# Expert weights in two sets, bias pieces paced by TensorE, the last batch's output begun by halves, and the start's splits in buffers of their own

### What is the reference?

```python
def ffn(x):                      # B, N, D, H, E = 4, 1024, 128, 16, 8
    x = x + msa(layernorm(x, ln1_w, ln1_b), w_qkv, w_proj)         # 16 heads of 8, no bias
    y = layernorm(x, ln2_w, ln2_b)
    logits = y @ gate_w + gate_b                                   # one expert of 8 for each token
    one_hot = jax.nn.one_hot(jnp.argmax(logits, -1), E)
    h = jax.nn.gelu(jnp.einsum('td,edh->teh', y, w1), approximate=True)
    return x + jnp.einsum('te,ted->td', one_hot, jnp.einsum('teh,ehd->ted', h, w2))

x = x + 0.5 * ffn(norm(x))
x = x + attn(norm(x))            # the same attention, with a relative position bias on the scores
x = x + 0.5 * ffn(norm(x))
```

### Which lines change?

1. **Weights in two sets.** `w1` and `w2` exist twice, and trip k of all (`trip_index`) uses set k modulo 2. Trips 0 and 1 of a set have their weights loaded at +13 to +16 after `route_step`, later trips two trips ahead. The first tokens are loaded at `first - 4`, and a trip's results are stored ahead of the next `load_w2`. [...]
2. **Paced pieces.** In steps 0 to 171 SP waits at every step until TensorE has made that step's first scores.
3. **The last batch.** Its first half's output moves from step 771 to 764 and its second from 779 to 771; the second has functions of its own, in which GpSimd prepares z before the projection and VectorE adds and normalizes. Routing follows at 781 instead of 789, the first trip at 807 instead of 815. The final store is made in two halves.
4. **The start.** The second half's split goes into buffers inside `probs`; memsets of `row_max`, the bank and two `k_staged` come first on VectorE, the third `k_staged` goes to GpSimd, and `pe_bias` waits for the bank's memset alone.

```diff
@@
 def output_step(n, b, h):
+    if (n, b, h) in LAST:
+        return STEPS - 4 + 7 * h
     return 8 * (WINDOWS * (n * B + b + 1) + h) + 3
@@
 def route_step(n, b):
+    if (n, b, 1) in LAST:
+        return output_step(n, b, 1) + 10
@@
+    def split_tiles(n, b, h):
+        if project_index[n, b, h] != 1:
+            return all_parts, qk
+        return probs[:, 0:3, :].bitcast(BF16).rearrange("p s (t c) -> p s t c", t=2), probs[:, 4:6, :]
@@
     def load_w1(sp, n, b, trip):
-        at = set_index[n, b]
-        sp.wait_ge(routed, at + 1)
-        if at or trip:
-            before = (n, b, trip - 1) if trip else (*SETS[at - 1], TRIPS - 1)
-            sp.wait_ge(taken, seat[("m_hidden", *before, SLOTS - 1)] + 1)
+        done = trip_index(n, b, trip)
+        sp.wait_ge(routed, set_index[n, b] + 1)
+        if done >= 2:
+            sp.wait_ge(taken, seat[("m_hidden", *trip_key(done - 2), SLOTS - 1)] + 1)
@@
     def sp_between(sp, step):
+        cutting = any(-1 - CUT_LOADS <= step - s < 15 for s in NEAR_STEPS)
+        if cutting or step // 8 * len(QUIET) < QUADS * (CUTS + STRIP_CUTS):
+            sp.wait_ge(scored, seat["exp", step // UNIT_STEPS, step % UNIT_STEPS * 4] + 1)
@@
-            if step == first - 2:
+            for trip in range(2):
+                if step == route_step(n, b) + 13 + 2 * trip:
+                    load_w1(sp, n, b, trip)
+                if step == route_step(n, b) + 14 + 2 * trip:
+                    load_w2(sp, n, b, trip)
+            if step == first - 4:
                 load_tokens(sp, n, b, 0)
-                load_w1(sp, n, b, 0)
-                load_w2(sp, n, b, 0)
@@
+    def pool_begin_last(pool, n, b, h):
+        first = group_tiles(b, h).start
+        pool.wait_ge(o_normed, ffn_index[n, b, h])
+        for t in range(4):
+            last = pool.tensor_scalar(z[:, t, :], k.x[:, first + t, :], mv[:, first + t, 0:1],
+                                      rstd[:, first + t:first + t + 1], op0=ALU.subtract, op1=ALU.mult)
+        last.then_inc(last_begun, 1)
+    def pool_end_last(pool, n, b, h):
+        x = k.x[:, group_tiles(b, h), :]
+        pool.wait_ge(o_stats, ffn_index[n, b, h] + 1)
+        link(pool, pool.tensor_scalar(moved_var[:, :], z_mv[:, :, 1], EPS, None, op0=ALU.add))
+        pool.tensor_tensor(z_rstd[:, :], moved_var[:, :], k.minus_half[:, :], op=ALU.pow).then_inc(last_scaled, 1)
+        link(pool, pool.tensor_scalar(attended[:, :, :], z[:, :, :], 0.5, None, op0=ALU.mult))
+        link(pool, pool.tensor_tensor(x, x, attended[:, :, :], op=ALU.add))
@@
+    def dve_add_last(dve, n, b, h):
+        dve.wait_ge(last_begun, 1)
+        dve.wait_ge(taken, seat["o_project", n, b, h] + 1)
+        dve.tensor_tensor(z[:, :, :], z[:, :, :], attended[:, :, :], op=ALU.add).then_inc(o_added, 1)
+    def dve_norm_last(dve, n, b, h):
+        dve.wait_ge(last_scaled, 1)
...
+        for t in range(4):
+            last = dve.tensor_scalar(zn[:, h * 4 + t, :], z[:, t, :], z_mv[:, t, 0:1], z_rstd[:, t:t + 1],
+                                     op0=ALU.subtract, op1=ALU.mult)
@@
-    nc = bacc.Bacc("TRN2", target_bir_lowering=False, num_devices=1)
+    nc = bacc.Bacc("TRN2", target_bir_lowering=False, num_devices=1, dynamic_dma_scratch_size=4096)
```

127 lines of the change are left out of this document (80 added, 47 removed).

### What did one profiled run look like?

The page is one execution under the profiler, slowest core; times in us unless marked ns, Lnnn a source line. Parts: engine busy times, 40 slices in busy tenths (PEclk is TensorE's granted clock), DMA queues, the critical chain, the costliest instruction groups (busy, mean ns, idle before and its releaser), DMA issues.

```text
span 2692.2 us, 63549 instructions
## 1 busy us (share of the span) xinstructions
PE 2393.4 (89%) x24940; PEld 947.9 (35%) x24940; DVE 1966.4 (73%) x3256; ACT 2023.6 (75%) x3724; POOL 807.2 (30%) x1087
## 2 busy tenths in 40 slices
PE   3899987888998999999999999999998998998824
PEld 1232323323533543443333333332223432533524
DVE  6988993687588579668888888898987697597000
ACT  1688875777788778777777777888988887888711
POOL 1353432443243151224333113114121033043051
PEclk7899998989999999999999999999999999999957
DMA  4333245534324542643533423211103304303324
GB/s 110 98 109 111 64 118 157 141 86 114 104 61 99 168 141 89 174 129 96 150 104 97 141 81 104 61 26 38 50 17 86 105 14 104 104 14 75 99 54 132
DMA packets 259826, 257.55 MB, mean 96 GB/s; under 512 B 48860, under 2 KB 216604, under 8 KB 255400
## 3 DMA queue, kind: packets, MB, share of 16 engines
q1 hardware_dynamic: 248264, 245.10, 31.5%
q0 software_dynamic: 11264, 8.40, 1.8%
HBM read 189.54 MB, written 76.15 MB: 99 GB/s over the span
## 4 chain that ended last, share of the span: by engine, by line
PE 54%; DVE 16%; ACT 7%; issue 7%; DMA 6%; SPq 6%; POOL 3%; POOLq 0%; DVEq 0%; ACTq 0%
PE psum L905 18%; DVE maxes L1209 12%; PE psum L832 10%; PE psum L867 8%; PE psum L888 4%; ACT probs L1092 4%; PE psum L1040 4%; DMA neg_max<-max_parts 3%; PE psum L1029 3%; PE psum L848 2%; SPq L468 2%; PE psum L956 2%; ACT L1092 2%; DMA q_staged<-neg_max 1%; DVE biased L1214 1%
## 5 line engine op out<-in xcount | busy, mean ns | idle before, releaser
L1092 ACT ACTIVATE probs<-psum 128x512 f32<-128x512 f32 x3072 | 1659.5, 598 | 320.3 <-PE psum L867 182.3
L1209 DVE TENSOR_REDUCE maxes<-psum 128x2 f32<-128x1024 f32 x1216 | 1435.4, 1218 | 394.6 <-PE psum L832 392.2
L905 PE MATMUL psum<-probs,v_ones 128*9 128x256 f32 (+1 forms) x11520 | 947.5, 401 | 0.0
L867 PE MATMUL psum<-q_staged,k_staged 51*128 51x512 bf16 (+1 forms) x3072 | 638.9, 384 | 62.5 <-ACT probs L1092 41.0
L832 PE MATMUL psum<-k_staged,q_staged 48*128 48x512 bf16 x3072 | 612.8, 395 | 78.9 <-DVE maxes L1209 50.0
L1214 DVE CUSTOM_DVE_ANT_0 biased<-psum,strips 128x512 bf16<-128x512 f32 x640 | 413.0, 687 | 113.7 <-PE psum L832 101.4
L644 POOL CAST max_parts<-max_turned 128x32 bf16<-128x32 f32 x96 | 20.1, 209 | 1318.9 <-DVE max_turned L1252 1318.9
L832 PEld LDWEIGHTS psum<-k_staged,q_staged 48*128 48x128 bf16 x3072 | 147.8, 93 | 725.2 <-DVE maxes L1209 364.2
L867 PEld LDWEIGHTS psum<-q_staged,k_staged 51*128 51x128 bf16 (+1 forms) x3072 | 258.5, 95 | 216.3 <-ACT probs L1092 96.6
L905 PEld LDWEIGHTS psum<-probs,v_ones 128*9 128x9 f32 x11520 | 171.1, 88 | 395.5 <-issue 282.5
L1029 PE MATMUL psum<-m_yt,m_w 128*128 128x128 f32 x960 | 133.7, 303 | 22.7 <-DMA m_w<-in_w 22.3
(11 more groups left out here) (143 smaller groups left out, 1571.7 us busy)
## 6 DMA issues: line engine op xcount, KB each, us to landing
m_w<-in_w SPq DMA_DIRECT2D x240, 256.0 KB, 3.4
near<-bias_near SPq DMA_DIRECT2D x16, 1920.0 KB, 9.7
q_staged<-q_parts SPq DMA_DIRECT2D x96, 192.0 KB
k_staged<-k_parts SPq DMA_DIRECT2D x96, 192.0 KB
strips<-bias_strips SPq DMA_DIRECT2D x16, 1152.0 KB, 5.6
q_parts<-p_part SPq DMA_DIRECT2D x24, 384.0 KB, 3.2
k_parts<-p_part SPq DMA_DIRECT2D x24, 384.0 KB, 3.8
bias_cuts<-bias_window SPq DMA_DIRECT2D x64, 120.0 KB
```

The source lines that it names most:

```text
L867: mm_ = pe.matmul(bank[:, :], k.kst[p][rows_, j // 2, kt * P:(kt + 1) * P], k.qst[p][rows_, j // 2, half * HALF:(half + 1) * HALF], start= ...
L905: last = pe.matmul(heads_bank[32 * j:32 * j + VC, columns], k.v[:, batch_of(u) * KT + kt, u % QUADS * 4 + j, :], probs[:, step % 3 * 4 + j ...
L1092: act.activation(probs[:, step % 3 * 4 + e % 4, :], bank[:, :], ACT.Exp).then_inc(taken, 1)
L1209: dve.reduce_max(maxes[u % 2][:, half, 2 * i:2 * i + 2, t, chunk], slot, AX.X).then_inc(drained, 1)
```

### How long did it take before?

| | us |
|---|---|
| median of 3 runs | 2681.46 (2679.43 to 2685.08) |
| profiled execution, its own time | 2694.05 |
| its span | 2692.2 |
| span: before the first exponential | 84.7 |
| span: 768 attention steps | 2457.4 |
| span: after the last exponential | 150.1 |
| busy: PE, ACT, DVE, POOL | 2393.4, 2023.6, 1966.4, 807.2 |

### What was expected?

TensorE, ScalarE and VectorE were taken to share the bound in attention, leaving DMA waits and the serial start and end to gain. Terms summed to 74.4, some 75 us, off the 2681.46 us median: 2606 us, range 2584 to 2636.

### What happened to the run time?

Change in run time: -2.2%.

| | before | after |
|---|---|---|
| median, us | 2681.31 (2679.43 to 2685.08) | 2622.64 (2619.42 to 2624.56) |
| ratio after / before | | 0.9778 [0.9761, 0.9795] |
| profiled execution, us | 2694.05 | 2624.56 |
| span: before the first exponential | 84.7 | 73.2 |
| span: 768 attention steps | 2457.4 | 2429.3 |

58.7 us less between the medians, inside the range, 16.6 us above the forecast of 2606. All three parts of the span became shorter, by 11.5, 28.1 and 29.9 us.

What follows compares the result with a forecast made beforehand.

Steps and rivals of the forecast that it cites:

- start: Before attention: with its own buffers the second half's split ends 11.9 us earlier (9 to 12.5).
- tokens, weights and clock at five later first trips: First trips of later sets: 19 us from token and weight waits, 5 us from faster products after shorter pauses.
- batch 0: Batch 0's first trip: token wait removed, maxima later, less SP work behind; 4 us gained (12 gained to 8 lost).
- pacing: SP waiting at every step to 171 spreads the pieces: 1 us gained (gain or loss 0 to 5).
- bursts: 1.5 MB of weights moving ahead of the maxima in each of seven blocks: 2 us lost (0 to 20).
- last batch's output, with the store in halves: End: first half's output inside attention, second half's on two engines, 20 us (14 to 24); store in halves 0.5.
- last set's trips, less the scatters' burst: End: shorter trip cycles, earlier layers and faster clock, 16 us (11 to 22), less 1 for weights beside the scatters.
- The clock's part: Later first trips: products slowed after pauses regain speed in three of five places, 5 us (0 to 7).
- the maxima then leave at about 410, and the scores wait for them until about 418: Batch 0's first trip: weight DMAs delay the maxima; scores, which now start after 416, wait longer, -3 us.
- the 20 to 30 named: Sign: TensorE's wait for `q_staged` stays within 20 to 30 us in total; past 40 means bursts mis-sized.
- descriptor memory: A case given chance 0.03; its claim and size are not in the text.
- the end is bound elsewhere: Rival: VectorE waits for GpSimd, weights precede tokens, clock stays low; end gives 18, not 36; 2624 us, chance 0.09.

Runs made afterwards that it cites:

- experiment 1: The second profile of before: the kernel before, unchanged, profiled once more; this profiled execution took 2687.42 us.
- experiment 2: The kernel before with the changed start alone (split buffers, memsets, `pe_bias`); 2675.57 us against 2685.19, ratio 0.9973.
- experiment 7: The changed kernel with the old output of the last batch and the final store in one; 2647.17 us.
- experiment 3: The kernel before with only the tokens of a set's first trip asked for two steps earlier, ahead of the maxima; 2689.65 us against 2685.19, ratio 1.0027.
- experiment 4: The changed kernel with first-trip tokens two steps later again, behind the maxima, weights still early and in two sets; 2652.77 us, ratio to before 0.9890.
- experiment 8: The kernel before with `dynamic_dma_scratch_size` at 4096 and nothing else; 2682.81 us against 2684.77, ratio 0.9991.
- experiment 6: The changed kernel without the waits that pace SP in steps 0 to 171; 2621.94 us, ratio 0.9771.
- experiment 9: The changed kernel with all 15 tiles of tokens of a third-stage set loaded at once into the strips' buffers; 2617.21 us, ratio 0.9751.
- experiment 10: All third-stage tokens loaded at once, plus the last set's token loads moved ahead of the fourth weight group, on the changed kernel; 2610.13 us, ratio 0.9734.
- experiment 11: The changed kernel with the four near bias cuts set 24 steps apart (steps 93, 117, 141, 165); 2607.73 us, ratio 0.9729.
- experiment 12: The changed kernel with third-stage tokens at once, the last set's ahead of the fourth weight group, and cuts at steps 93, 117, 149, 173; 2600.06 us, ratio 0.9679.
- experiment 5: The kernel before, one weight set, with first-trip weights six steps and tokens two steps earlier, both ahead of the maxima; 2662.61 us against 2682.18, ratio 0.9910.

### Why was the prediction nearly right, and what it missed?

The working promised 74.4 us; against the second profile of before 62.9 were gained. By its steps:

| step | predicted | measured | from |
|---|---|---|---|
| start | 11.9 | 11.4 | two traces, experiment 2 |
| tokens, weights and clock at five later first trips | 24 | 24.8 | blocks 3, 9, 10, 11; the fifth place is in block 2, next line |
| batch 0, pacing, bursts (blocks 0 to 2) | 4 + 1 - 2 | -6.0 | blocks 0 to 2; -2.6 by more profiles, see below |
| other blocks | 0 | 2.2 | blocks 4 to 8 |
| last batch's output, with the store in halves | 20.5 | 23.2 | experiment 7 |
| last set's trips, less the scatters' burst | 15 | 7.3 | what is left of 30.5 |

**The start** was right: the chain was independent of everything behind it.

**The later first trips** were right in their sum and wrong in their parts. I credited 16.5 us to the tokens and named the maxima's round trip as next; experiments 3 and 4 show that tokens and weights were both late by the same amount, and that the saving is that of the pair. The sum does not hang on one profile: blocks 3 and 9 to 11 take 823.3 us on average in the four profiles with the old order (before, experiments 1, 2 and 8) and 799.1 in the seven with the new one (the changed kernel, experiments 6, 7 and 9 to 12), 24.2 less. The clock's part was probably too small. The stretches of blocks 9, 10 and 11 (columns as above), first in the second profile of before:

```profile
1923.10:2122.60 199.50, 184.67 (x1779) 71.23 (x1775) 155.93 (x184) 169.09 (x310) 40.59 (x68) 0.97 0.25 65
2122.60:2327.30 204.70, 190.29 (x1827) 76.59 (x1823) 155.60 (x183) 173.94 (x318) 53.04 (x76) 0.97 0.29 75
2327.30:2534.90 207.60, 191.91 (x1771) 80.12 (x1767) 124.84 (x154) 172.19 (x317) 52.14 (x72) 0.95 0.25 65
```

and in the changed kernel:

```profile
1909.90:2102.90 193.00, 181.29 (x1779) 71.11 (x1782) 155.85 (x184) 168.69 (x310) 40.44 (x68) 1.00 0.28 72
2102.90:2304.00 201.10, 188.28 (x1827) 76.39 (x1827) 155.51 (x183) 173.55 (x318) 52.89 (x76) 0.99 0.30 75
2304.00:2502.50 198.50, 186.57 (x1783) 78.36 (x1779) 125.97 (x162) 172.75 (x318) 58.08 (x79) 0.99 0.25 67
```

Of 19.2 us gained 10.7 are TensorE's own busy time (566.87 to 556.14), for about the same number of products, at a granted clock of 0.99 to 1.00 instead of 0.95 to 0.97; the other 8.5 are idle time. Against experiment 8's profile, which has the old order too, it is 4.2 us of busy time (560.34) and 8.2 of idle time. Put down to the clock, that is 4 to 11 us in three blocks, an estimate from these rows; I had taken 5 for all five places.

**Batch 0** failed at the step "the maxima then leave at about 410, and the scores wait for them until about 418": the maxima went out at 401.5, but the turn itself waited, until 408.06. I had taken it that tokens asked for in front of the maxima would be there. The wait began at 390.94 us. Until 400.72, 9.8 us, the tokens had not been issued, since SP was still at the bias pieces; from there they took 7.3 us to land. Over 383 to 401 us the 16 DMA engines were busy 0.71 of the time with 197 GB/s. I had weighed such traffic for the weights in front of the maxima, and here it stood ahead of the tokens: 7.3 us behind it, 2.7 in the earlier trace rows, where the engines were busy 0.19 of the 9.3 us before the issue, with 57 GB/s (403.3 to 412.6 us). That the traffic made the landing longer was my estimate and is not shown: in experiment 10 the tokens took 2.8 us behind a share of 0.68. Experiment 11 shows that the overlap of two cuts' pieces costs 11 us of block 1. At the first trip its whole gain is SP's list: the time until the issue fell from 9.8 to 4.6 us, and the landing, 8.3 us, became no shorter.

**Pacing and bursts** were small, as said: experiment 6 shows no effect of the one, and the waits for `q_staged` grew to 27.7 us, inside the 20 to 30 named. But the bursts are not what made them grow. They are 26.7 and 28.2 us in experiments 3 and 5, where the tokens stand ahead of the maxima, and 18.4 in experiment 4, which has the early weights and late tokens. So some 8 us of waits go with the tokens' place, for which I had left 0.4 us at each of five places. Of the 6 us lost in blocks 0 to 2 more than half is the choice of the profile: they take 635.5 us on average in the four profiles with the old order and 638.1 in the five with the new one and the same bias steps. The chance of 0.03 for descriptor memory stood for `dynamic_dma_scratch_size` at 4096; no run shows a cost of it, and experiment 8 measured a ratio of 0.9991 [0.9978, 1.0004] for it alone.

**The output** with its store was undersized by 2.7 us. The clash of VectorE's normalization with GpSimd's halving, for which I took 1.5, cost about 0.6: it took 1.71 us, and four such pieces took 1.11 at the start, beside GpSimd's small operations of 128x4. Nor did the first half lengthen attention by the 1.5 that I had put: 2429.3 us with it and 2428.6 without.

**The last set's trips** are the term that was wrong. "In each the layer would have begun when y_t was copied" assumed that the next tokens would be there, with nothing ahead of them. They have one buffer, and their loads share SP's list with weight groups of 2.7 to 2.9 us; every second trip waited 3.6 to 3.9 us, and the products behind each wait took 5.46 us instead of 2.92. I had expected four cycles of 47.0 - 11.6 - 3 = 32.4 us and 40.15 were measured; experiment 9 takes the waits for tokens away and has 32.1. The tokens of the first trip were 3.5 us late (routing to turn 18.3 us against 14.8), where I had allowed 2. This is the rival "the end is bound elsewhere" in its second mechanism, the weight groups ahead of the tokens; the whole end gave 30.5, between that rival's 18 and my 36.

**From profile to median.** The forecast took the same 75 us from the profile of 2694.05 us and from the median 12.6 below it, so the length of that profile cancels. What does not cancel is that the terms are compared with a profile. The second profile of before lies 6.1 us above the first median of 2681.31 and 2.2 above the one of 2685.19 beside it; the changed kernel's lies 1.9 above its own. So 62.9 us between the profiles are 58.7 between the medians, 4.2 less. Of the 16.6 us by which 2606 was too low, 11.5 are the terms above, 4.2 this difference, and the rest rounding (74.4 to 75, and the forecast to 2606). What made the first profile long in blocks 2 and 3 stays open.

### What carries over to other kernels?

Where two loads are needed one after the other and both stand behind the same queue entry, moving one of them can be worth nothing (experiments 3 and 4 here): price the pair, and ask of each queue what the moved load still stands behind. In blocks 9 to 11 of this kernel 8.2 to 8.5 us of TensorE's idle time went, and with it 4.2 to 10.7 us of its busy time. When a releaser seems to have been done long ago, look at what stood ahead of it in its own engine's list. A prediction made from one profile should be compared with a second profile of the same kernel before its distance to the median is used as a constant.

### What did the runs show of the hardware?

- In the last set the 24 products of a hidden layer behind pauses of 3.02 to 22.89 us took 4.27 to 5.46 us over all runs, in the changed kernel's third trip 5.46 us at a granted clock of 0.50, and in its second, without a pause, 2.92 us at 1.00. In the kernel before the granted clock was 1.00 from 2460 to 2467 us, 0.50 from 2468 to 2478 and 1.00 again from 2479, and most of the layer of 4.64 us in the earlier trace rows lies in the middle stretch. Not every pause inside attention had slow products behind it: before batch 0's first trip the turn waited 15.37 us, and the layer, 5 us later, took 2.92 us at 1.00. In three blocks the engine's busy time fell by 10.7 us when 8.5 us of idle time went (by 4.2 with 8.2 against experiment 8).
- Load to use of the same 192 KB of tokens took 2.7 us in the earlier trace rows, with a DMA share of 0.19 in the 9.3 us before the issue; 2.8 us in experiment 10 (first part of the load), with 0.68 in the 3.0 us before; 7.3 us in the changed kernel, with 0.71 over 383 to 401 us; and 8.3 us in experiment 11, with 0.55 in the 12.7 us before. The share before the issue alone does not order them.
- VectorE beside GpSimd was not held up alike: its normalization of four pieces took 3.31 us beside a memset of `k_staged` (1.80 us) and a following one, 1.11 us beside operations of 128x4, and 1.71 us beside a TENSOR_SCALAR of 1.51 us. Beside the memsets VectorE's first two pieces ended at 17.58 and 17.64 us, just after the second memset at 17.50. Beside the TENSOR_SCALAR the second piece began and ended inside it (2520.95 to 2521.28 us in 2520.34 to 2521.85), and it took its 1.51 us (1.50 in the kernel before).
- `dynamic_dma_scratch_size` at 4096 cost nothing measurable with 128 indirect DMAs (experiment 8, ratio 0.9991 [0.9978, 1.0004]).
